# Cross-attention with an image-prompt branch: transposed probabilities computed a second time from the scores instead of by TensorE transposes

## The edit

The four TensorE transposes of a unit's probabilities go away. In their place TensorE computes the scores again with keys as the stationary operand (keys on the partitions, 256 queries as columns), and ScalarE's exponential of them is written directly as the transposed probabilities. Since the maximum now varies along the free dimension, it cannot be a bias: it is added by the matmul, through four more rows of the stacks (96 to 99) that hold the negated maxima, high and low part for each of two heads, against ones and zeros in `ks`. For that the maxima of five units are split by VectorE, transposed by TensorE, copied by ScalarE and moved into `qs` by a transfer. A unit is now a pair of heads with both blocks of queries, and units go through the pairs in the order of their residue modulo four. The second scores run six steps behind the step of the first ones' unit, the products seven, VectorE's part eight; `prob` holds a whole batch. The pieces on the shared bank have a new order and one counter; queries and stacks are filled one batch ahead, the output finishes up to three behind. The setup loads and splits are reordered, with padded weights prepared in the inputs.

```diff
--- before.py
+++ after.py
-HU = 4
-UNITS = H // HU * QB
+UNITS = PAIRS
...
+RES = P // QUAD
+PAIR_AT = [m * RES + r for r in range(RES) for m in range(KC) if m * RES + r < PAIRS]
+FIRST = [sum(1 for p in PAIR_AT if p % RES < r) for r in range(RES + 1)]
+HALF = UNITS // 2
+NM_ROWS = 2 * 2 * HALF
+NM_AT = PARTS * QUAD
...
+PIECES = [(K_ROWS, 1), (K_TRANSPOSED, 1), (OUT1, -3), (Q01, 2), (PIP, -2), (TILE2, -2), (TILES01, -2),
+          (VG, 1), (OUT0, -2), (Q2, 2)]
+PASSES = range(-2, B + 3)
...
-        negmax = sb("negmax", [P, 2, HU])
-        prob = sb("prob", [P, 4, HU, T])
-        probT = sb("probT", [T, 2, HU, P])
-        yp = sb("yp", [P, HU, T])
+        nm = sb("nm", [P, 2, QB, 2, HALF])
+        nm_parts = sb("nm_parts", [P, 2, QB, NM_ROWS])
+        nmT = [sb(f"nmT{i}", [NM_ROWS, S], f32r) for i in range(2)]
+        prob = sb("prob", [P, UNITS, QB * 2, T])
+        probT = sb("probT", [T, 2, 2, S])
...
-        transP = ps("transP", [P, 512])
+        stP = ps("stP", [P, 512])
...
+            def max_rows(b, g):
+                if not is_batch(b):
+                    return
+                sp.wait_ge(nmT_ready, 2 * b + g + 1)
+                sp.dma_start(qs[b % 2][NM_AT:DEPTH, HALF * g:HALF * (g + 1), :].bitcast(f32),
+                             nmT[g][:].bitcast(f32)).then_inc(nm_in[g], 16)
...
-            def scores(b, par, pair, u):
+                last.then_inc(bank_mm, 1)
+            def scores(b, u):
                 if not is_unit(b, u):
                     return
-                g, q = u // QB, u % QB
-                if u == 0:
-                    pe.wait_ge(*parts_in(qs_in[par], pair))
-                    pe.wait_ge(*parts_in(ks_in[par], pair))
-                    if isinstance(b, int) and b == 0:
-                        pe.wait_ge(stacks_cleared, 1)
+                if u in FIRST:
+                    pe.wait_ge(*stack_of(b, FIRST.index(u)))
+                if b == 0 and u == 0:
+                    pe.wait_ge(vip_ready, 2)
+                    pe.wait_ge(ip_inv, 1)
                 wait(pe, exp_done, UNITS * b + u - 1)
-                for j in range(2):
-                    last = mm(scoresP[u % 2][:, 2 * T_ALL * j:2 * T_ALL * (j + 1)],
-                              qs[par][:, 2 * g + j, q * P:(q + 1) * P], ks[par][:, 2 * g + j, :],
+                for q in range(QB):
+                    last = mm(scoresP[u % 2][:, 2 * T_ALL * q:2 * T_ALL * (q + 1)],
+                              qs[b % 2][0:NM_AT, u, q * P:(q + 1) * P], ks[b % 2][0:NM_AT, u, :],
                               start=True, stop=True)
                 last.then_inc(scores_mm, 1)
-            def transposes(b, par, u):
+            def max_transposes(b, g):
+                if not is_batch(b):
+                    return
+                pe.wait_ge(nm_split, 2 * b + g + 1)
+                wait(pe, probT_ready, UNITS * b + HALF * g + HALF - 7)
+                for q in range(QB):
+                    last = tr(stP[0:NM_ROWS, q * P:(q + 1) * P], nm_parts[:, g, q, :], ident[:])
+                last.then_inc(nm_mm, 1)
+            def scores_transposed(b, u):
                 if not is_unit(b, u):
                     return
-                pe.wait_ge(exp_done, UNITS * b + u + 1)
+                if u % HALF == 0:
+                    pe.wait_ge(nm_in[u // HALF], 16 * (b + 1))
+                if b == 0 and u == 0:
+                    pe.wait_ge(max_columns, 2)
                 wait(pe, probT_ready, UNITS * b + u)
-                for h in range(HU):
-                    last = tr(transP[0:T, h * P:(h + 1) * P], prob[:, (2 * par + u) % 4, h, :], ident[:])
-                last.then_inc(trans_mm, 1)
-            def products(b, par, u):
+                for h in range(2):
+                    last = mm(stP[0:T, h * S:(h + 1) * S], ks[b % 2][:, u, h * T_ALL:h * T_ALL + T],
+                              qs[b % 2][:, u, :], start=True, stop=True)
+                last.then_inc(st_mm, 1)
+            def products(b, u):
                 if not is_unit(b, u):
                     return
...
                 wait(pe, zlo_done, UNITS * b + u - 1)
-                for h in range(HU):
-                    r = h % 2
-                    last = mm(yP[u % 2][:, h // 2, r * YW:(r + 1) * YW], probT[:, u % 2, h, :],
-                              rhs[par][:, u // QB * 2 + h // 2, r * ZW:r * ZW + YW], start=True, stop=True)
+                for q in range(QB):
+                    for h in range(2):
+                        last = mm(yP[u % 2][:, q, h * YW:(h + 1) * YW], probT[:, u % 2, h, q * P:(q + 1) * P],
+                                  rhs[b % 2][:, PAIR_AT[u], h * ZW:h * ZW + YW], start=True, stop=True)
                 last.then_inc(y_mm, 1)
-            SHARED = [(back, -2, 2), (back, -2, 3), (back, -2, 4), (vg, 1, 0), (kq, 2, Q01),
-                      (kq, 2, K_ROWS), (kq, 2, K_TRANSPOSED), (kq, 2, Q2), (back, -1, 0), (back, -1, 1)]
-            def batch(b, par, pair):
-                for u in range(UNITS):
-                    what, off, piece = SHARED[u]
-                    what(b + off, (par + off) % 2, pair + (par + off) // 2, piece)
-                    if u == 4 and isinstance(b, int) and b == -2:
-                        image_prompt()
-                    if u == 0 and isinstance(b, int) and b == -1:
-                        units_may_start()
-                    if u + 2 < UNITS:
-                        scores(b, par, pair, u + 2)
+            for b in PASSES:
+                for s in range(UNITS):
+                    piece, off = PIECES[s]
+                    bank_piece(piece, b + off)
+                    if b == -2 and s == 3:
+                        ip_keys()
+                    if b == -1 and s == 1:
+                        ip_values()
+                    if b == -1 and s == 3:
+                        ip_spread()
+                    scores(*unit(b, s + 2))
+                    if s % HALF == HALF - 1:
+                        max_transposes(b, s // HALF)
+                        products(*unit(b, s - 7))
+                        if is_batch(b):
+                            pe.wait_ge(nmT_ready, 2 * b + s // HALF + 1)
+                        scores_transposed(*unit(b, s - 6))
                     else:
-                        scores(b + 1, 1 - par, pair + par, u + 2 - UNITS)
-                    transposes(b, par, u)
-                    if u:
-                        products(b, par, u - 1)
-                    else:
-                        products(b - 1, 1 - par, UNITS - 1)
-            every_batch(pe, batch)
+                        scores_transposed(*unit(b, s - 6))
+                        products(*unit(b, s - 7))
...
+            def exp_unit(b, u):
                 if not is_unit(b, u):
                     return
-                act.wait_ge(trans_mm, UNITS * b + u + 1)
+                act.wait_ge(max_done, UNITS * b + u + 1)
+                wait(act, yp_done, UNITS * (b - 1) + u + 1)
+                if u == 0:
+                    wait(act, fused_done, b - 2)
+                sc = scoresP[u % 2][:, 0:2 * QB * T_ALL].rearrange("p (k t) -> p k t", t=T_ALL)
+                copy(heads_of(sip[b % 3], u),
+                     sc[:, :, T:T_ALL].rearrange("p (q h) n -> p q h n", q=QB))
+                for k in range(2 * QB):
+                    last = nc.scalar.activation(prob[:, u, k, :], sc[:, k, 0:T], ACT.Exp,
+                                                bias=nm[:, u // HALF, k // 2, k % 2, u % HALF:u % HALF + 1])
+                last.then_inc(exp_done, 1)
+            def max_rows(b, g):
+                if not is_batch(b):
+                    return
+                act.wait_ge(nm_mm, 2 * b + g + 1)
+                wait(act, nm_in[g], 16 * b)
+                copy(nmT[g][:], stP[0:NM_ROWS, 0:S]).then_inc(nmT_ready, 1)
+            def exp_transposed(b, u):
+                if not is_unit(b, u):
+                    return
+                act.wait_ge(st_mm, UNITS * b + u + 1)
                 wait(act, y_mm, UNITS * b + u - 1)
-                copy(probT[:, u % 2, :, :], transP[0:T, :].rearrange("t (h s) -> t h s", h=HU)
-                     ).then_inc(probT_ready, 1)
...
+                nc.scalar.activation(probT[:, u % 2], stP[0:T, :].rearrange("t (h s) -> t h s", h=2),
+                                     ACT.Exp).then_inc(probT_ready, 1)
...
+            for b in PASSES:
+                for s in range(UNITS):
+                    piece, off = PIECES[s]
+                    if piece in BEFORE_EXP:
+                        bank_piece(piece, b + off)
+                    if s == 0:
+                        split_x(b + 2)
+                    exp_unit(*unit(b, s + 1))
+                    if s % HALF == HALF - 1:
+                        max_rows(b, s // HALF)
+                    if piece not in BEFORE_EXP:
+                        bank_piece(piece, b + off)
+                    exp_transposed(*unit(b, s - 6))
...
+            def set_max_columns():
```

(244 more changed lines are left out.)

654 lines of the change are left out of this document (282 added, 372 removed).

## What the kernel has to compute

```
q = heads(hidden_states @ W_q)
k_t = heads(text_ehs @ W_k)
v_t = heads(text_ehs @ W_v)
scores_t = jnp.einsum('bhsd,bhtd->bhst', q, k_t) * attn_scale
probs_t = jax.nn.softmax(scores_t, axis=-1)
text_out = jnp.einsum('bhst,bhtd->bhsd', probs_t, v_t)
k_ip = heads(ip_ehs @ W_k_ip)
v_ip = heads(ip_ehs @ W_v_ip)
attn_scores = jnp.einsum('bhsd,bhnd->bhsn', q, k_ip) * attn_scale
qsem = jnp.einsum('bhst,bte->bhse', probs_t, text_ehs)
qsem = _l2norm(qsem)
ip_n = _l2norm(ip_ehs)
sem = jnp.einsum('bhse,bne->bhsn', qsem, ip_n)
fused = attn_scores + SEM_SCALE * sem
probs_ip = jax.nn.softmax(fused, axis=-1)
probs_ip = probs_ip * spatial_mask[None, None, :, None]
ip_out = jnp.einsum('bhsn,bhnd->bhsd', probs_ip, v_ip)
out = (text_out + ip_out) @ W_out + b_out + residual
```

## Baseline

| | |
|---|---|
| time before, median of 3 runs | 966.32 us (964.59 to 967.01) |
| the profiled execution's own time | 966.16 us |
| its span | 964.4 us |
| PE busy | 919.0 us, 95% |
| DVE busy | 799.1 us, 83% |
| ACT busy | 732.5 us, 76% |
| POOL busy | 609.5 us, 63% |
| mean granted TensorE clock | 0.977 |

### Profiler output for the unedited kernel

The page is one execution under the profiler, slowest core; times in us unless marked ns, Lnnn a source line. Parts: engine busy times, 40 slices in busy tenths (PEclk is TensorE's granted clock), DMA queues, the critical chain, the costliest instruction groups (busy, mean ns, idle before and its releaser), DMA issues.

```text
span 964.4 us, 25215 instructions
## 1 busy us (share of the span) xinstructions
PE 919.0 (95%) x7210; PEld 894.3 (93%) x7210; DVE 799.1 (83%) x3972; ACT 732.5 (76%) x2569; POOL 609.5 (63%) x552
## 2 busy tenths in 40 slices
PE   5679999999999999999999999999999999999994
PEld 4579999999999999999999999999999999999883
DVE  3749888888888888888888888888888888888882
ACT  2368888788788887888888788788877878888760
POOL 2537676666776766667676666767666667676441
PEclk9779999999999999999999999999999999999995
DMA  7255444545444444544455445345454544543300
GB/s 221 64 128 141 121 124 124 126 124 138 115 115 122 129 126 121 137 115 121 120 122 129 126 128 143 97 122 129 121 129 121 140 111 115 128 122 102 95 29 28
DMA packets 112286, 114.97 MB, mean 119 GB/s; under 512 B 16194, under 2 KB 105236, under 8 KB 112148
## 3 DMA queue, kind: packets, MB, share of 16 engines
q1 hardware_dynamic: 111620, 113.18, 46.3%
q10 hardware_dynamic: 528, 0.17, 0.1%
HBM read 41.53 MB, written 10.81 MB: 54 GB/s over the span
## 4 chain that ended last, share of the span: by engine, by line
PE 90%; DVE 4%; SPq 2%; ACT 1%; DMA 1%; POOL 1%; issue 1%; ACTq 0%; DVEq 0%; POOLq 0%
PE yP L480 30%; PE sharedP L353 22%; PE transP L467 14%; PE scoresP L456 7%; PE sharedP L425 5%; PE sharedP L397 2%; PE sharedP L395 2%; PE sharedP L431 2%; PE sharedP L399 2%; SPq L280 2%; DMA y_both<-in_wvi 1%; PE sharedP L380 1%; DVE yp L759 1%; PE sharedP L417 1%; ACT prob L623 1%
## 5 line engine op out<-in xcount | busy, mean ns | idle before, releaser
L480 PE MATMUL yP<-rhs,probT 116*128 116x138 f32 x2560 | 354.8, 281 | 0.0
L623 ACT ACTIVATE prob<-scoresP,negmax 128x116 f32<-128x116 f32 x1280 | 354.3, 371 | 0.0
L759 DVE SCALAR_TENSOR_TENSOR yp<-yP,prob 128x116 f32<-128x116 f32 x1280 | 278.4, 273 | 80.0 <-PE yP L480 79.8
L480 PEld LDWEIGHTS yP<-rhs,probT 116*128 116x128 f32 x2560 | 323.1, 190 | 0.0
L989 POOL TENSOR_TENSOR rnorm<-norm2c,expo 128x24 f32<-128x24 f32 x64 | 225.3, 3521 | 54.9 <-DVE norm2c L802 54.9
L746 DVE TENSOR_REDUCE negmax<-scoresP 128x4 f32<-128x464 f32 x320 | 202.6, 633 | 19.2 <-PE scoresP L456 12.8
L609 ACT COPY probT<-transP 116x512 f32<-116x512 f32 x320 | 190.8, 596 | 31.2 <-PE transP L467 31.2
L467 PE MATMUL transP<-ident,prob 128*116 128x128 f32 x1280 | 193.6, 274 | 0.7 <-ACT probT L609 0.4
L467 PEld LDWEIGHTS transP<-ident,prob 128*116 128x116 f32 x1280 | 141.2, 135 | 4.0 <-issue 1.8
L456 PE MATMUL scoresP<-ks,qs 128*128 128x240 f32 x640 | 136.8, 296 | 7.3 <-ACT prob L623 4.0
L938 POOL TENSOR_TENSOR clo<-cT,cvhi 128x480 fp32r<-128x480 f32 x32 | 39.7, 1240 | 136.4 <-ACT cvhi L602 136.4
(11 more groups left out here) (126 smaller groups left out, 1781.5 us busy)
## 6 DMA issues: line engine op xcount, KB each, us to landing
qs<-qhi SPq DMA_DIRECT2D x128, 96.0 KB, 2.2
ks<-kdhi SPq DMA_DIRECT2D x128, 90.0 KB, 2.2
xn_both<-in_x SPq DMA_DIRECT2D x32, 320.0 KB, 4.8
out_y<-y_both SPq DMA_DIRECT2D x32, 320.0 KB, 5.0
xT<-in_xt SPq DMA_DIRECT2D x32, 256.0 KB, 3.0
qs<-qhi SPq DMA_DIRECT2D x128, 64.0 KB, 2.1
cT<-in_ctxt SPq DMA_DIRECT2D x32, 240.0 KB, 3.0
ks<-kdhi SPq DMA_DIRECT2D x128, 60.0 KB, 2.0
```

The costliest lines, as they stand in the source:

```text
L480: last = mm(yP[u % 2][:, h // 2, r * YW:(r + 1) * YW], probT[:, u % 2, h, :], rhs[par][:, u // QB * 2 + h // 2, r * ZW:r * ZW + YW], start ...
L623: last = nc.scalar.activation(prob[:, (2 * par + u) % 4, h, :], sc[:, h, 0:T], ACT.Exp, bias=negmax[:, u % 2, h:h + 1])
L759: last = v.scalar_tensor_tensor(yp[:, h, :], yP[u % 2][:, h // 2, at:at + T], 1.0, prob[:, (2 * par + u) % 4, h, :], ALU.mult, ALU.mult, a ...
```

## On the chip

Change in run time: +8.5%.

The kernel with the change takes 1047.83 us (median; 1046.5 to 1048.83), the one before 965.8 us: a ratio of 1.0848 (95% interval 1.0827 to 1.087). It is 82 us slower where 34 us less was forecast. The span of the profiled execution is 1047.0 us, the mean granted clock 0.976.

What follows compares the result with a forecast made beforehand. Taking TensorE to bound the steady stage, it saved 64 us on transposes, paid 14 for the maxima (net 50), added 22 of waits and took off 6 for filling and draining: 966 − 50 + 22 − 6 = 932 us, range 912 to 956.

Steps and rivals of the forecast that it cites:

- the 0.7 us a batch in which TensorE was to wait: TensorE waiting for ScalarE's copy of the maxima and VectorE freeing the shared bank: about 0.7 us a batch, 22 us.
- That TensorE bounds the steady stage before, and that the path is TensorE's alone: Windows from 120 to 900 us: TensorE practically always busy at full clock, VectorE 87%, ScalarE 81%; chain of waits TensorE alone.
- 64 us saved by two score matmuls in place of four transposes: TensorE, per unit: 0.44 us of transposes out, about 0.24 us of score matmuls in; 64 us saved over 320 units.
- 14 us for the transposes of the maxima: TensorE, per batch: four added transposes of the maxima at 0.44 us for four, 14 us over 32 batches.
- VectorE going from 24.1 to about 24.6 us a batch: VectorE gains 128 small splits, each under 243 ns, some 15 us; 94% busy in a batch of about 26.3 us.
- The way to a slower end, put at 975 us: Transposed-scores bank and maxima round trip make TensorE wait over 1.6 us a batch, plus deeper draining; 975 at 2.0; slower 0.09.
- A shorter filling and longer draining, 6 us less in sum: Run's ends: first batches need less ahead, draining lengthens by about six units; a few us each, about 6 us saved.

## Looking back

### Why the prediction was wrong

The forecast was 932 us (912 to 956); measured were 1047.83 us, against 965.8 us before. The step that failed is the 0.7 us a batch in which TensorE was to wait, drawn from VectorE's mean load: TensorE lost about 3.7 us a batch in waits and gaps, and a batch took 30.5 us where it had taken 27.8. The main cause is VectorE's work at the turn of the batch. A batch runs in ten steps, 0 to 9; from step 9 to step 2 of the next one the changed kernel gives VectorE the filling of the product block, the image-prompt scores and probabilities, the low part of the input and a residual, beside TensorE's short pieces there, and part of it runs beside GpSimd's long operations and is stretched up to four times (the last product of the probabilities from 325 to 1295 ns). In 13.3 of every 30.5 us VectorE is busy 98% of the time and TensorE only 80%. With VectorE's order changed alone the kernel took 986 us; with its order kept and GpSimd's two heavy pieces (the low part of the context and the spreading of the keys) cut down to a few columns, 975 us; with both, 964 us, level with the kernel before (965 us). So 84 us hang on this, as much as the whole loss of 82 us.

- That TensorE bounds the steady stage before, and that the path is TensorE's alone: right. It was busy 279.88 of 280 us there.
- 64 us saved by two score matmuls in place of four transposes: right for the matmuls, too large for the time. The pair takes 0.24 us where the transposes took 0.44, as forecast; without the maxima that is 1.9 us a batch. But with VectorE relieved and no maxima a batch takes 26.4 us against 27.8 us, so about 0.5 us is given back: around the short shared pieces TensorE takes longer from the products to the piece that follows them (1.18 us in the step with the transposes of the keys, 0.85 us before the change). Over 32 batches the net is 45 us, of which 37 us show in the time (928.06 against 965.29 us).
- 14 us for the transposes of the maxima: right for the transposes, but the path of the maxima was mis-sized. The whole of it costs 36 us once VectorE is relieved (964.12 against 928.06 us): 0.44 us of transposes a batch, as forecast, and about 0.6 us in which TensorE waits for ScalarE's copy. That wait was foreseen in kind, within the 0.7 us for all waits. The path eats up the saving: exchange and maxima together leave 1.2 us, within noise.
- VectorE going from 24.1 to about 24.6 us a batch: this step failed. It became 26.5 us. The count of 128 splits was right, but they took 25 us (196 ns each) and not 15; and the other durations were taken over from the kernel before, where the same operations stood elsewhere against GpSimd. Three of them, the products for the product block and the last two of the probabilities, became 52 us longer.
- 0.7 us of waits a batch, from a mean load of 94%: this is the step that decided the result. The waits and gaps were about 3.7 us a batch (30.5 us less the 26.4 of a full TensorE without the maxima and the 0.44 of their transposes). The load was averaged over the batch, when the new order puts some 8 us of VectorE's extras into four steps, among them the one with the transposes of the keys, a shared piece of 0.3 us on TensorE. In the kernel before the larger of these extras stood next to TensorE's long pieces (the filling of the product block beside one of 2.0 us, the probabilities beside one of 1.9 us). The diff has the bunching in it, step by step; the stretching it does not show.
- The way to a slower end, put at 975 us, named the single bank of the second scores and the round trip of the maxima. The direction was right, the mechanism not: without the path of the maxima the change still took 1020.93 us.
- A shorter filling and longer draining, 6 us less in sum: near. Outside of 32 batch periods the span has 71 us (1047.0 − 32 × 30.5), against 75 us before, so 4 us less.

That the order of the pieces on the shared bank is not it, was tested too: freeing the bank of the keys earlier on ScalarE removed TensorE's wait for it and made the kernel 46 us slower, since the wait moved behind VectorE, became one long gap of 2.62 us, and the granted clock fell after it.

What stays open: how the 84 us divide between place and stretching. The two remedies overlap, since moving an operation also takes it away from GpSimd's work. Quieting GpSimd also shortens GpSimd's own chain, which was not tested apart; the trace of the change speaks against it, since in the steady stage no other engine waited for GpSimd. It is not shown either why 0.5 us a batch of the saving is lost around the short shared pieces.

### What to carry to other kernels

Load in per cent of a period says little when two engines are near full: lay out what each engine does in every step of the software pipeline, and put one engine's extras next to the other's long pieces. Before an operation of VectorE is moved, look at what GpSimd does at its new place: a short operation can last as long as the GpSimd instruction beside it (1.40 beside 1.35 us here). A trade of matmuls for a shorter form must be charged with the whole round trip that it needs (here transposes, copy and wait, as large as the saving).

### What the runs showed of the hardware

Operations of VectorE that read two operands from SBUF stretched beside GpSimd's subtractions and multiplications: 128x160 from 326 to 1295 ns, 116x40 from 190 to 887 ns, 128x40 from about 200 to 889 ns. A copy within SBUF, with one operand, stretched too (116x1044 from 754 to 1070 ns). Operations that read PSUM (the products, 272 to 274 ns; the row maximum, 633 to 637 ns) kept their time in every kernel. With GpSimd's pieces cut down VectorE's busy time was 88 us less over the run. The Trainium skill, page "SBUF — State Buffer", section "SBUF: two separate sides", says that VectorE and GpSimd share a port pair: an operation of VectorE with two inputs in SBUF, beside one of GpSimd that reads SBUF, has one of the two hold the pair for its whole instruction while the other is blocked. The trace agrees for these: the 128x160 product started 0.13 us into a GpSimd instruction of 1.35 us and ended 0.18 us after its end.

It does not agree for GpSimd's powers (`rnorm`, with both inputs in SBUF). In the kernel before, VectorE's 128x768 subtraction with two operands from SBUF (`xlo`, from 504.21 us) ran for 0.7 us within one of them (from 502.02 us, 2.89 us long) and kept its time: 0.95 us, as with GpSimd idle in the kernel after.

TensorE's granted clock stayed at 1.00 with two gaps of 1.25 and 1.36 us a batch, 4 us apart. With the two joined into one of 2.62 us a batch it fell at all but two of the gaps in the steady stage; after one of them, from 526 us on, it had a mean of 0.66 over 5 us, and the mean over the run went from 0.976 to 0.917. About the same idle time in one piece cost more than in two.
